# A language-model tower on one core: the front of the kernel put in another order, its gates computed by 4, 4 and 8 tiles

### Which function is being tuned?

```python
# 1 token part: gated embedding, one of 5 expert matrices
gate = gate_table[ids] * 128
frac = (1e9 * gate - floor(1e9 * gate)) / 1e9
mask = (arange(128) < gate) + frac
xm = emb_table[ids] * mask
eidx = clip(floor_divide(mask.sum(-1), 25), 0, 4)
h = (xm @ expert_w[eidx].T + expert_b[eidx])
# 2 state-space part on x = layernorm(h), two layers
A = -exp(A_log[i]); Bm = x @ W_B[i] + b_B[i]; Cm = x @ W_C[i] + b_C[i]
dt = softplus(x @ W_dt[i] + b_dt[i])
# 16 states n per feature, scanned along the 1024 tokens
s[t] = exp(dt * A) * s[t-1] + dt * x * Bm
y = gelu(sum_n(Cm * s) + D_skip[i] * x) @ W_mix[i] + b_mix[i]
x = x + layernorm(y) * ln_g[i] + ln_b[i]
h = h + x @ W_dec + b_dec
# 3 mixture of 8 experts, top 2, on layernorm(h); capacity 640 rows each
h = h + moe(layernorm(h))
```

### What does the change do?

- The embedding gathers are 4, 4 and 8 tiles, in one unbroken run of 16, and the gates follow them in three lots. VectorE masks groups 0 and 1 with a fused form (`mask_fused`); GpSimd masks groups 2 and 3 after the third lot.
- The 0/1 rows `sel`, with which TensorE spreads rows, come from a 128x32 tile `sel_col` that ScalarE widens. VectorE no longer clears `sel` and GpSimd no longer writes the 128x3968 part of it. GpSimd clears the tile of zeros before the masks.
- VectorE clears the bias and projection tiles before it waits for the ids. The centring of `W_mix` moves to GpSimd, that of `b_mix` into phase one.
- The B, C and step-size projections of the first sequence stand ahead of, and between, the expert products of group 3. The step-size product has banks 7 and 0 in place of 2 and 3, so its ScalarE operations are four halves in place of two whole ones.
- Groups 2 and 3 (the second sequence) are normalised, transposed and copied into `hT` within the first phase.
- `b_dec` is added by GpSimd, half ahead of phase one, half in the last phase; before, VectorE added all of it ahead of phase one.
- SyncE waits for the third lot before it stores the zeros; the waits for the zeroed rows and for the last transposes stand within the first loads of B and C.

```diff
     TPS = NT // NSEQ
+    GATED = (range(0, TPG), range(TPG, 2 * TPG), range(TPS, NT))
...
         dskip = sb("dskip", [P, NL, P])
+        sel_col = sb("sel_col", [P, NSPLIT * NS])
+        wmean = sb("wmean", [P, NL])
...
         big = sb("big", [P, NS, L])
-        z = h_ring[:, 2:4, :].rearrange("p a b -> p (a b)").rearrange("p (j d) -> p j d", d=D)
         out_sb = h_ring[:, 0:2, :].rearrange("p a b -> p (a b)").rearrange("p (j d) -> p j d", d=D)
...
         xT = [big[:, 15, i * HALF:(i + 1) * HALF] for i in range(2)]
+        z = [h_ring[:, 2, i * HALF:(i + 1) * HALF].rearrange("p (q d) -> p q d", d=D) for i in range(2)] \
+            + [big[:, 15, i * HALF:(i + 1) * HALF].rearrange("p (q d) -> p q d", d=D) for i in range(2)]
         zero = big[:, 4:14, :].rearrange("p a b -> p (a b)")[:, 0:ROWS * (D + 2) // P]
...
         masked = [sem(f"masked{i}") for i in range(NSEQ)]
-        emb_in = [sem(f"emb_in{i}") for i in range(NSEQ)]
+        emb_in = [sem(f"emb_in{i}") for i in range(len(GATED))]
         c_in = [sem(f"c_in{k}") for k in range(CR // 2)]
...
         pool_u_ready, dskip_ready, dt_sum = sem("pool_u_ready"), sem("dskip_ready"), sem("dt_sum")
+        sel_col_ready, wmix_summed, wmix_centred = sem("sel_col_ready"), sem("wmix_summed"), sem("wmix_centred")
         got = [sem(f"got{g}") for g in range(NG)]
...
-        def dt_banks(p):
-            return two_banks(p) if p else bank(2, 2)
+        def dt_halves(p):
+            return [(None, two_banks(p))] if p else [(0, bank(7)), (1, bank(0))]
...
         DVE_PREP = (10, 12)
+        BDEC_UNIT = 2
         POOL_PREP = (11, 12)
+        PE_FRONT = ((0, 1), (0, 1), (2, 1))
         PE_ROUTER = ((5, 1), (7, 1), (7, 1))
...
                 last = v.tensor_tensor(xm[g % 2][:, q, :], emb[:, TPG * g + q, 0:D], buffer[:, q, :], ALU.mult)
+            last.then_inc(masked[g // 2], 1)
+
+        def mask_fused(v, own, g):
+
+            js = slice(TPG * g, TPG * (g + 1))
+            if g % 2:
+                own.engine.wait_ge(masked[g // 2], 1)
+            own.link(v.tensor_tensor(mk[g // 2], iota_d[:, None, :].broadcast_to([P, TPG, D]),
+                                     gate[:, 0, js][:, :, None].broadcast_to([P, TPG, D]), ALU.is_lt))
+            for q in range(TPG):
+                j = TPG * g + q
+                last = v.scalar_tensor_tensor(xm[g % 2][:, q, :], mk[g // 2][:, q, :], gate[:, 4, j:j + 1],
+                                              emb[:, j, 0:D], ALU.add, ALU.mult)
             last.then_inc(masked[g // 2], 1)
...
             sp.wait_ge(zero_ready, 1)
-            sp.wait_ge(emb_in[1], 16 * NT // NSEQ)
+            sp.wait_ge(emb_in[2], 16 * len(GATED[2]))
             sp.dma_start(x_rows.rearrange("(p n) d -> p (n d)", p=P), zero).then_inc(zeroed, 16)
...
                     sp.wait_ge(y_tok_ready, 2 * NG)
-                    sp.wait_ge(zeroed, 16 * 2)
                 for k in range(NS // 2):
+                    if p == 0 and k == 2:
+                        sp.wait_ge(zeroed, 16 * 2)
                     m = NS // 2 * p + k
...
                         n = POOLED[k]
+                        if p == 0 and k == 0:
+                            sp.wait_ge(zeroed, 16 * 2)
+                        if p == 0 and k == 3:
+                            sp.wait_ge(zT_ready, NG)
                         if p > 0:
...
-            def gather(h):
-
-                for j in range(h * NT // NSEQ, (h + 1) * NT // NSEQ):
+            own.link(v.memset(sel_col[:, :], 0.0))
+            for k in range(3):
+                last = v.affine_select(sel_col[:, :], sel_col[:, :], [[-1, NSPLIT * NS]], ALU.not_equal, 1.0, -32 * k, 1)
+                if k < 2:
+                    own.link(last)
+            last.then_inc(sel_col_ready, 1)
+
+            def gather(i):
+
+                for j in GATED[i]:
                     v.indirect_dma_start(emb[:, j, :], None, emb_gate,
-                                         bass.IndirectOffsetOnAxis(ap=idx[:, j:j + 1], axis=0)).then_inc(emb_in[h], 16)
-
-            def select_rows(n0, n1, k):
-                part_ = sel[:, n0:n1, :]
-                return v.affine_select(part_, part_, [[-1, n1 - n0], [0, P]], ALU.not_equal, 1.0, -32 * k - n0, 1)
+                                         bass.IndirectOffsetOnAxis(ap=idx[:, j:j + 1], axis=0)).then_inc(emb_in[i], 16)
...
             pool.wait_ge(idx_ready, 1)
-            gather(0)
-            pool.wait_ge(filled, 1)
-            own.link(select_rows(0, 1, 0))
-            own.link(select_rows(0, 1, 1))
-            select_rows(0, 1, 2).then_inc(sel_ready, 1)
-            gather(1)
-
-            pool.wait_ge(gates_ready, 2)
+            for i in range(len(GATED)):
+                gather(i)
+            v.memset(zero, 0.0).then_inc(zero_ready, 1)
+            pool.wait_ge(gates_ready, len(GATED))
             for g in range(NG // 2, NG):
                 mask(v, own, g)
-            v.memset(zero, 0.0).then_inc(zero_ready, 1)
-            for k in range(3):
-                own.link(select_rows(1, NSPLIT * NS, k))
+            pool.wait_ge(filled, 1)
             v.affine_select(tri[:, :], ones_bf[:, :], [[1, P]], ALU.is_gt, 0.0, 0, -1)
...
             v.iota(iota_cap[:, :], [[CAP, NE]], 0, 0, allow_small_or_imprecise_dtypes=True).then_inc(consts_ready, 1)
+            pool.wait_ge(wmix_summed, 1)
+            own.link(v.tensor_scalar(wmean[:, :], wmean[:, :], 1.0 / D, None, ALU.mult))
+            for l in range(NL):
+                last = v.tensor_scalar(wmix[:, l, :], wmix[:, l, :], wmean[:, l:l + 1], None, ALU.subtract)
+            last.then_inc(wmix_centred, 1)
+
+            def add_bdec(h):
+
+                pool.wait_ge(z_ready, (h + 1) * NG // NSEQ)
+                js = slice(h * TPS, (h + 1) * TPS)
+                v.tensor_tensor(tok[:, js, :], tok[:, js, :], bdec_bc[:, None, :].broadcast_to([P, TPS, D]), ALU.add)\
+                    .then_inc(bdec_added, 1)
+
+            add_bdec(0)
...
                         step_product(POOLED.index(n + 3))
+                    if p + 1 == NPH and n == BDEC_UNIT:
+                        add_bdec(1)
                     if p + 1 < NPH and n == POOL_PREP[0]:
...
             v.preload_act_table_set("natural_log_exp_and_others")
+            act.wait_ge(sel_col_ready, 1)
+            v.activation(sel[:, :, :], sel_col[:, :, None].broadcast_to([P, NSPLIT * NS, P]), ACT.Copy).then_inc(sel_ready, 1)
             act.wait_ge(weights_in, 16 * N_LOADS)
...
-            def normalise(g):
+            def first_deviation(g):
                 js = slice(TPG * g, TPG * (g + 1))
...
                 reciprocal_root(rstd[:, 0, js], mv[:, js, 1], rstd[:, 1, js]).then_inc(rstd_ready, 1)
+
+            def normalise(g):
                 act.wait_ge(shift_ready, g + 1)
-                for j in range(TPG * g, TPG * (g + 1)):
-                    last = v.activation(z[:, j, :], tok[:, j, :], ACT.Identity, bias=rstd[:, 2, j:j + 1],
+                for q in range(TPG):
+                    j = TPG * g + q
+                    last = v.activation(z[g][:, q, :], tok[:, j, :], ACT.Identity, bias=rstd[:, 2, j:j + 1],
                                         scale=rstd[:, 0, j:j + 1])
...
-                act.wait_ge(gates_ready, g // 2 + 1)
+                act.wait_ge(gates_ready, (1, 2, 3, 3)[g])
                 act.wait_ge(y_tok_ready, 2 * g + pr_ + 1)
...
             copy_xT(0)
-            for g in range(NG):
-                take_first(g, 0)
-                if g + 1 < NG:
-                    copy_xT(g + 1)
-                take_first(g, 1)
-                if g > 0:
-                    normalise(g - 1)
-                if g > 1:
-                    copy_hT(g - 2)
-            normalise(NG - 1)
+            take_first(0, 0)
+            copy_xT(1)
+            take_first(0, 1)
+            first_deviation(0)
+            take_first(1, 0)
+            normalise(0)
+            take_first(1, 1)
+            first_deviation(1)
+            copy_xT(2)
+            normalise(1)
+            copy_hT(0)
+            take_first(2, 0)
+            copy_xT(3)
+            copy_hT(1)
+            take_first(2, 1)
+            first_deviation(2)
...
                 act.wait_ge(dt_psum, p + 1)
-                own.mark(v.activation(work[:, 0, :], dt_banks(p), ACT.Abs, bias=cols[:, 0, l:l + 1]))
-                v.activation(work[:, 1, :], dt_banks(p), ACT.Relu, bias=cols[:, 0, l:l + 1]).then_inc(relu_done, 1)
+                for half, x in dt_halves(p):
+                    own.mark(v.activation(part_of(work[:, 0, :], half), x, ACT.Abs, bias=cols[:, 0, l:l + 1]))
+                    last = v.activation(part_of(work[:, 1, :], half), x, ACT.Relu, bias=cols[:, 0, l:l + 1])
+                last.then_inc(relu_done, 1)
...
+                act.wait_ge(mean_ready, 1)
                 bias = cols[:, 2, p // NSEQ:p // NSEQ + 1]
...
             b_and_c(0)
+            take_first(3, 0)
             abs_and_relu(0)
```

(146 more changed lines are left out.)

### What does the profiler show before the change?

The page is one execution under the profiler, slowest core; times in us unless marked ns, Lnnn a source line. Parts: engine busy times, 40 slices in busy tenths (PEclk is TensorE's granted clock), DMA queues, the critical chain, the costliest instruction groups (busy, mean ns, idle before and its releaser), DMA issues.

```text
span 475.8 us, 4129 instructions
## 1 busy us (share of the span) xinstructions
PE 317.5 (67%) x1136; PEld 173.0 (36%) x1136; DVE 326.6 (69%) x601; ACT 181.0 (38%) x238; POOL 313.1 (66%) x210
## 2 busy tenths in 40 slices
PE   0299543887887678876798765975400899999900
PEld 0155221332333233332333323423300688878700
DVE  6678759899996899969999699489660122131115
ACT  1124584258076380764717630143110322333202
POOL 6769506899899687996979964326775045554432
PEclk9999975999899799997889969787555799999975
DMA  3403659908961089510895100021111133433035
GB/s 94 106 11 140 263 184 319 371 24 241 378 216 54 10 265 350 214 55 11 265 371 198 50 0 0 0 90 34 56 39 52 32 118 97 137 104 97 17 104 166
DMA packets 42616, 63.45 MB, mean 133 GB/s; under 512 B 7858, under 2 KB 17643, under 8 KB 42342
## 3 DMA queue, kind: packets, MB, share of 16 engines
q1 hardware_dynamic: 39782, 58.68, 37.5%
q0 software_dynamic: 2816, 4.57, 3.3%
HBM read 53.39 MB, written 11.08 MB: 136 GB/s over the span
## 4 chain that ended last, share of the span: by engine, by line
DVE 38%; PE 29%; issue 14%; DMA 7%; ACT 5%; POOL 4%; SPq 1%; DVEq 0%; POOLq 0%; ACTq 0%
PE ps L1051 27%; DVE h_ring L983 19%; DVE ps L970 5%; DMA big<-in_W 3%; POOL x_rows L492 2%; DVE tok L789 1%; DMA a_ring<-y_tok 1%; DVE ps L839 1%; DVE h_ring L1038 1%; ACT ps L664 1%; POOL g_ring L466 1%; POOL big L421 1%; DVE dt L940 1%; DVE stats L772 1%; DMA big<-in_emb_gate,idx 1%
## 5 line engine op out<-in xcount | busy, mean ns | idle before, releaser
L466 POOL TENSOR_TENSOR g_ring<-h_ring,big 128x1024 f32<-128x1024 f32 x64 | 150.9, 2373 | 61.6 <-issue 33.9
L1051 PE MATMUL ps<-g_ring,ident 128*128 128x512 f32 x256 | 134.0, 654 | 0.9 <-POOL g_ring L466 0.9
L983 DVE TENSOR_TENSOR_SCAN h_ring<-a_ring,ps 128x1024 f32<-128x1024 f32 x48 | 108.3, 2275 | 8.0 <-issue 7.6
L1051 PE MATMUL ps<-split,sel 96*128 96x512 bf16 (+1 forms) x128 | 43.3, 404 | 59.9 <-DVE h_ring L983 57.3
L1051 PE MATMUL ps<-big 128*128 128x128 f32 (+1 forms) x448 | 75.6, 327 | 3.4 <-ACT big L685 1.0
L504 POOL DMA_INDIRECT y_tok<-big,dest_i x40 | 38.8, 971 | 53.3 <-DVE big L1021 42.7
L1051 PEld LDWEIGHTS ps<-g_ring,ident 128*128 128x128 f32 x256 | 53.6, 210 | 55.4 <-issue 45.6
L1051 PEld LDWEIGHTS ps<-big 128*128 128x128 f32 x448 | 59.9, 194 | 16.6 <-issue 5.6
L970 DVE TENSOR_TENSOR ps<-du,ps 128x1024 f32<-128x1024 f32 x48 | 57.4, 1215 | 5.0 <-PE ps L1051 4.8
L664 ACT ACTIVATE a_ring<-dt,negA 128x1024 f32<-128x1024 f32 x48 | 53.6, 1138 | 15.0 <-DVE h_ring L983 13.4
L685 ACT ACTIVATE big<-ps,b_sb 128x640 f32<-128x640 f32 x32 | 25.4, 794 | 74.7 <-PE ps L1051 74.7
(11 more groups left out here) (172 smaller groups left out, 353.4 us busy)
## 6 DMA issues: line engine op xcount, KB each, us to landing
big<-c_dram SPq DMA_DIRECT2D x64, 512.0 KB, 8.2
big<-b_dram SPq DMA_DIRECT2D x32, 256.0 KB, 8.8
big<-in_W SPq DMA_DIRECT2D x16, 256.0 KB, 3.3
x_rows<-big SPq DMA_DIRECT2D x1, 2600.0 KB, 9.6
big<-x_rows SPq DMA_DIRECT2D x8, 325.0 KB, 3.1
y_tok<-big SPq DMA_DIRECT2D x1, 2048.0 KB, 14.0
a_ring<-y_tok SPq DMA_DIRECT2D x8, 256.0 KB, 4.7
out<-h_ring SPq DMA_DIRECT2D x4, 256.0 KB, 2.5
```

The costliest lines, as they stand in the source:

```text
L466: v.tensor_tensor(g_ring[:, n % GU, :], h_ring[:, n % GU, :], big[:, u % CR, :], ALU.mult)\
L983: v.tensor_tensor_scan(h_ring[:, n % GU, :], a_, u_, 0.0, ALU.mult, ALU.add).then_inc(scanned, 1)
L1051: return v.matmul(out_ap, lhsT, rhs, start=start, stop=stop)
```

### What were the times without the change?

| | before |
|---|---|
| median of 3 runs | 478.1 us (477.69 to 480.4) |
| the profiled execution: time / span | 477.55 / 475.8 us |
| VectorE busy | 326.6 us (69%) |
| TensorE busy | 317.5 us (67%) |
| GpSimd busy | 313.1 us (66%) |
| ScalarE busy | 181.0 us (38%) |

### What was expected?

The prediction took a chain of phases on VectorE (busy 82.77 of 90 us) as the bound, so only the first step product's start moves the end. Sum: 478.1 - 3.0 + 0.3 = 475.4 us; range 471.0 to 478.4 us.

### What happened to the run time?

Run time went up by 0.67%.

The changed kernel takes 482.34 us (median of 9 runs, 481.76 to 484.44), beside 479.85 us for the kernel before on the same chips (477.69 to 481.06). The ratio is 1.0067, with a 95% interval of 1.0047 to 1.0087: slower by 0.7%, some 3 us. The two medians are 2.49 us apart. The forecast was 475.4 us.

A forecast was written before the change was run, and what follows sets the result against it.

The forecast's parts named there:

- The moved work fits idle engines: Phase one: normalising (1.65 us twice on ScalarE), transposes and small VectorE operations fit idle engines; 0.3 us allowed.
- the 7 us idle in 90: Phase one: idle time given for the engines that take on the second sequence, about 7 us in 90.
- The way to the other side: Phase one: SyncE holds the last C loads for late transposes; 5 us lost gives 480 us; chance of slower 0.10.
- The first step product at 67.4: End of the front: the first step product starts at 67.4 us, 3.0 us sooner than 70.42.
- the decoder bias left the chain: Ahead of the first step product: VectorE's 2.23 us addition of the decoder bias is removed from the chain.
- the projections went ahead: Front: projections, with 5.41 us of TensorE work that begins at 56.60 us, start before the last expert products.
- ScalarE's order held back group 2: Front: ScalarE puts the first group's normalising, 1.65 us, before the next selection and group 2's copy; TensorE waits.
- 60 was forecast: Front: the last expert products come at about 60 us.
- 65.5: Front: the step size is done by 65.5 us, after the logarithm by 63.
- the estimate was 32: Front: third gates stand behind the first group's combining until 32 us; GpSimd's first mask begins some 3 us later.

### Why was the prediction wrong?

**The measured outcome, and its main cause.** The kernel became 0.7% slower (ratio 1.0067, 1.0047 to 1.0087) because one copy was put in ScalarE's list ahead of an exponential that it has nothing to do with. (A phase scans 16 states; unit 6 is the seventh of them.) In the first phase ScalarE waits 13.73 us for TensorE's transposes of the last four tiles; the exponential of unit 6 stands behind that wait, and VectorE scans unit 6 at 96.56 in place of 92.96 us. From the first scan to the last it takes 240.36 us, 3.30 us more than before. With the transposes put one step earlier in TensorE's list, and nothing else, the same distance is 237.09 us and the kernel takes 478.25 us, 0.9969 of the kernel before (0.9948 to 0.9991).

**"The moved work fits idle engines; I allow 0.3 us for it."** This is the step that failed worst. It counted busy time: 1.65 us twice for normalising and some short operations, on engines with room. The durations are right, and ScalarE had even more room than was said: the 7 us idle in 90 are VectorE's, ScalarE was busy for only 43.14 of them. But busy time is not the cost here. What costs is where in a list a piece waits, and for whom. The sum had no term for when the transposes would be done. In TensorE's list they stand behind the spreading of a row of B, which waits for a scan of VectorE until 91.21 us, and 2.74 us of sums; they end at 94.82 us, 13.7 us after ScalarE got to the copy. Allowed: 0.3 us; measured: 3.30 us.

**The way to the other side.** The prediction named the right event, the late transposes, and priced it at 5 us through SyncE, which holds the last C loads. That mechanism is there, but it was hidden. With ScalarE's copy moved out of the way and the transposes left late, GpSimd waited 2.0 us for C, and the scan of unit 11 came 2.1 us late. With the C loads also let past the wait, both were gone, and the distance from the first scan to the last was 237.31 us. So the same late event held two queues; ScalarE's bill, 3.5 us, covered that of SyncE, about 2.1 us. (The kernel with the copy moved alone took 486.11 us in all, as it lost another 4.4 us in the preparations of later phases; the distances are the evidence here, not its total.)

**"The first step product at 67.4: 3.0 us sooner."** In the profile it started at 70.53 us, 0.1 us later than before. The direction of each part was right: the decoder bias left the chain, the projections went ahead, ScalarE's order held back group 2. Missing was a term for TensorE's clock. TensorE has little to do from 33 to 43 us (2.41 us busy), its granted clock falls, from 43.0 to 48.1 us it is 0.59, a mix of the full 2.4 GHz and 1.2 GHz, and the first expert product of group 2 takes 5.15 us; at full clock in the kernel before such a product takes 3.00. When 15 needless products filled the wait, the clock was 1.00 there, the product took 3 us, and the first step product started at 68.46 us, 2.07 us sooner. In the kernel before this place had the full clock, with TensorE busy for 22.14 of the 24 us from 28 to 52 us. The Trainium skill, "TensorE: Matmul & The Clock Gate", section "What's actually happening", ties the clock to how busy the engine has been of late; the run with the needless products agrees (0.59 against 1.00 in the same window). The rest of the missed 3.1 us, about 1 us, was not tested. With the wait filled, the last expert products ended at 60.7 us where 60 was forecast, and the step size was done at 66.45 us where 65.5 was: VectorE took it up behind the last group's statistics, 1.7 us after the logarithm. Ahead of both, the third gates were done at 33.6 us where the estimate was 32, and VectorE's next combining stood right behind them.

**ScalarE's order in the front.** That ScalarE's normalising ahead of the selection, and the deviation ahead of the copy, make TensorE wait was foreseen, and taken as given in the sum. With both turned round the stretch from the first combining to the first scan was 2.27 us shorter, and the kernel took 481.37 us beside 482.34.

**The sum.** The forecast was 3.0 us less for the front and 0.3 us more for the moved work. In the profiles the front gives +0.1, the scan phases +3.3, and the tail +0.7 us, which makes the 4.1 us between the spans. The medians are only 2.49 us apart, as the profile before is of an execution 2.30 us below its median. And the same front is not always equally fast: four kernels with this front in the same order started the first step product at 70.53, 71.11, 71.77 and 72.07 us. So the +0.1 of the front is sure to no better than a microsecond or two. An estimate from the medians, less what the scan phases took more in the profiles, gives front and tail together: 0.8 us gained in the changed kernel (2.49 less 3.30), 1.6 us with the transposes one step earlier, nothing with the copy moved and the C loads let past the wait. By each of these they gave less than the 3.0 us that were forecast for the front. The tail is the same work in the same order, and its difference in the profiles was not tested: in the two kernels whose scan phases were as short as before it was 167.2 and 167.1 us, with 166.05 before.

### What carries over to other kernels?

Work that is moved to an engine with idle time goes into that engine's list, and its cost is the time by which its input is late, not its busy time: for each moved piece find when the producer's own list gets to it, and put the piece behind everything that is needed sooner. When one late event holds several queues, the longest wait can hide the others in the profile, as 3.5 us hid 2.1 here; freeing one queue uncovers the next, so move the event itself where that can be done. And an early start that leaves TensorE with little to do for ten microseconds is partly paid back by the clock of what follows, here with 2.07 us.

### What did the runs show that was not expected?

A gain in the front can be lost again far behind it. With 15 needless products in TensorE's wait the first scan started 2.07 us sooner than in the changed kernel, and the kernel was slower, 1.0118 of the kernel before in place of 1.0067. Most of the loss lies at the same place in phases two and three, the preparation of the next phase: one scan there follows the one before it after 6.55 us in place of 4.23. The B and C projection (`hT,wbc`) of phase two, and the subtraction behind it (`rest`), in the timelines of the changed kernel:

```profile
164.95 2.75 PE L1114 MATMUL ps<-hT,wbc 128*128 128x512 f32 x4
169.02 0.98 DVE L885 TENSOR_TENSOR rest<-bc,split 96x512 f32<-96x512 f32 x1 [1.04 <-ACT split L647]
```

and in the kernel with only the copy moved, where it was worst:

```profile
164.69 3.62 PE L1114 MATMUL ps<-hT,wbc 128*128 128x512 f32 x4
169.38 2.36 POOL L502 TENSOR_TENSOR g_ring<-h_ring,big 128x1024 f32<-128x1024 f32 x1 [0.18 <-PE ps L1114]
169.64 2.65 DVE L885 TENSOR_TENSOR rest<-bc,split 96x512 f32<-96x512 f32 x1 [1.92 <-ACT split L647]
172.21 2.27 DVE L1040 TENSOR_TENSOR_SCAN h_ring<-ps,big 128x1024 f32<-128x1024 f32 x1
```

Two things add up, each read from the traces and neither changed alone. TensorE has idled for some 7 us (6.89) and works at half clock; here the clock rises later in its work (0.50 in the four microseconds from 163.3 us, against 0.61 from 163.6 us in the changed kernel), and the projection takes 0.87 us more. Then VectorE's subtraction, 0.69 us in the front while GpSimd is idle, begins 0.26 us behind a GpSimd product of 2.36 us and takes 2.65 us; it ends 0.55 us after that product. In the changed kernel it began when a GpSimd product, the first of three back to back from 167.11 us (7.54 us together), was nearly done, at about 169.45 us by 2.34 us for one; it took 0.98 us and ended at 170.00, 0.55 us after that product too. The Trainium skill, "SBUF — State Buffer", section "SBUF: two separate sides", says that a VectorE operation with two operands in SBUF and a GpSimd operation that reads SBUF exclude each other for their whole length, the first to start holding the other; both ends, 0.55 us after the product's, agree. With the 15 needless products it is the same: the projection takes 3.26 us, and the subtraction begins 0.1 us behind a GpSimd product, takes 2.78 us and ends 0.55 us after it. Over phases two and three this came to 4.4 us more than in the changed kernel, with the copy moved alone as with the 15 needless products; the kernel before, the changed one and three of its six variants do not have it. What decides when the clock rises was not isolated, so whether a given shift of the front meets this loss stays open.
